# Group statistics of late pieces taken as sums about a reference point on ScalarE and VectorE, added up by TensorE

### Which function is being tuned?

```python
def _gn(v, G=32, eps=1e-05):
    g = v.reshape(B_, H_, W_, G, C_ // G)
    m = jnp.mean(g, axis=(1, 2, 4), keepdims=True)
    s = jnp.var(g, axis=(1, 2, 4), keepdims=True)
    return ((g - m) / jnp.sqrt(s + eps)).reshape(v.shape)

def _L0_conv_ref(x, w_qkv, w_proj, b_proj):
    qkv = (x @ w_qkv.T).reshape(B, T, N, 3, H, hd)
    ...
    attn = jnp.einsum('bhnqd,bhnkd->bhnqk', q, k) * scale
    attn = jnp.where(causal_mask, -jnp.inf, attn)
    attn = jax.nn.softmax(attn, axis=-1)
    out = jnp.einsum('bhnqk,bhnkd->bhnqd', attn, v)
    ...
    return out @ w_proj.T + b_proj

return x + _L0_conv_ref(_gn(x), w_qkv, w_proj, b_proj)
```

### Which lines change?

The last eight pieces are cut a little otherwise. Only pieces 0, 1, 2, 3 and 5 get range statistics. Of pieces 4 and 6, ScalarE takes both sums (of x - ref and of its square); of pieces 7 to 11 VectorE takes the first sum and ScalarE the second. TensorE adds the ranged part's moments, and then each piece's sums, into one bank: two group products a piece, with two 128-wide steps of zeros behind each of the first five. The group sums are read from PSUM directly, without a copy. The zero products ahead of it are three steps of 384 columns (two from the end of piece 3's statistics, one from the end of piece 5's).

```diff
@@ -47,13 +47,21 @@
 
 
 
-PIECE_W = [KC * n for n in BLOCK_N] + [1024, 1024, 512, 512, 480, 432, 384, 336]
+PIECE_W = [KC * n for n in BLOCK_N] + [1024, 1024, 512, 512, 512, 480, 368, 272]
 assert sum(PIECE_W) == KC * N * T
 PIECES = len(PIECE_W)
 PIECE_AT = [sum(PIECE_W[:i]) for i in range(PIECES + 1)]
 STATS_MAX = 512
-STATS = [-(-wide // STATS_MAX) for wide in PIECE_W]
+
+
+RANGED = (0, 1, 2, 3, 5)
+SCALAR_SUMMED = (4, 6)
+SUMMED = SCALAR_SUMMED + (7, 8, 9, 10, 11)
+assert sorted(RANGED + SUMMED) == list(range(PIECES))
+STATS = [-(-wide // STATS_MAX) if i in RANGED else 0 for i, wide in enumerate(PIECE_W)]
 STATS_AT = [sum(STATS[:i]) for i in range(PIECES + 1)]
+SCRAP = max(PIECE_W[i] for i in SUMMED)
+RANGED_SHARE = sum(PIECE_W[i] for i in RANGED) / sum(PIECE_W)
 
 
 
...
@@ -164,10 +168,11 @@
 
         raw = sb("raw", [P, STATS_AT[-1], 6])
         first_mv = sb("first_mv", [P, 2])
-        mvs = [sb(f"mv{i}", [P, 2]) for i in range(2)]
+        mv = sb("mv", [P, 2])
         ref = sb("ref", [P, 1])
-        moments = [sb(f"moments{i}", [P, 3]) for i in range(2)]
-        group = sb("group", [P, 3])
+        below_ref = sb("below_ref", [P, 1])
+        moments = sb("moments", [P, 3])
+        sums = sb("sums", [P, len(SUMMED), 2])
         var = sb("var", [P, 1])
         mean = sb("mean", [P, 1])
         rstd = sb("rstd", [P, 1])
...
@@ -182,7 +187,10 @@
         o_bank = ctx.enter_context(nc.psum_tensor("o_bank", [P, PAIR, 512], F32))
 
         ref_ps = o_bank[:, 0, 0:1]
+
         group_ps = o_bank[:, 1, 0:3]
+
+        scraps = [k_pair[i][:, :, :, :, :].rearrange("p e n s k -> p (e n s k)")[:, 0:2 * SCRAP] for i in range(2)]
 
         def v_of(t):
 
...
@@ -387,17 +397,26 @@
             pe.wait_ge(idle_cleared, 1)
             pe.wait_ge(first_mean, 1)
             over_groups(ref_ps, member, first_mv[:, 0:1], start=True, stop=True).then_inc(ref_summed, 1)
-            for i in AWAKE:
-                pe.wait_ge(raw_done, STATS_AT[i])
-                keep_awake(1)
-            pe.wait_ge(shares_ready, 2)
+            pe.wait_ge(raw_done, STATS_AT[4])
+            keep_awake(2)
+            pe.wait_ge(raw_done, STATS_AT[-1])
+            keep_awake(1)
+            pe.wait_ge(shares_ready, 3)
             pe.wait_ge(moments_ready, 1)
-            over_groups(group_ps, shares[0], moments[0][:, :], start=True, stop=False)
-            pe.wait_ge(raw_done, STATS_AT[-1])
+            over_groups(group_ps, mean_share, moments[:, :], start=True, stop=False)
+            for n, i in enumerate(SUMMED):
+                if i not in SCALAR_SUMMED:
+                    pe.wait_ge(vector_summed, n + 1 - len(SCALAR_SUMMED))
+                    over_groups(group_ps[:, 0:1], off_share, sums[:, n, 0:1], start=False, stop=False)
+                pe.wait_ge(scalar_summed, n + 1 + min(n + 1, len(SCALAR_SUMMED)))
+                if i in SCALAR_SUMMED:
+                    over_groups(group_ps[:, 0:1], off_share, sums[:, n, 0:1], start=False, stop=False)
+                mm = over_groups(group_ps[:, 1:3], sum_share, sums[:, n, :], start=False, stop=i == SUMMED[-1])
+                if i in SUMMED[:-2]:
+                    keep_awake(2, P)
+            mm.then_inc(group_summed, 1)
+            keep_awake(1)
             keep_awake(2, P)
-            pe.wait_ge(moments_ready, 2)
-            over_groups(group_ps, shares[1], moments[1][:, :], start=False, stop=True).then_inc(group_summed, 1)
-            keep_awake(2)
             for unit in PROLOGUE:
                 product(unit)
 
...
@@ -460,6 +479,20 @@
                 act.wait_ge(x_loaded[b], 16)
                 act.copy(xs[0][:, :, own_tokens(b)], piece(x_all, b)).then_inc(x_hi, 1)
 
+            act.wait_ge(ref_kept, 2)
+            done = 0
+            for n, i in enumerate(SUMMED):
+                act.wait_ge(x_loaded[i], 16)
+                src = x_all[:, PIECE_AT[i]:PIECE_AT[i + 1]]
+                for column, function in enumerate((ACT.Identity, ACT.Square)):
+                    if column or i in SCALAR_SUMMED:
+                        at = SCRAP * (done % 2)
+                        wait(act, scalar_summed, done - 1)
+                        done += 1
+                        act.activation(scraps[0][:, at:at + PIECE_W[i]], src, function, bias=below_ref[:, :],
+                                       accum_out=sums[:, n, column:column + 1]).then_inc(scalar_summed, 1)
+
+            act.wait_ge(scalar_summed, done)
             act.wait_ge(rstd_ready, 1)
             for kind, k, at in W_STEPS:
                 n = KINDS.index(kind)
...
@@ -553,28 +586,40 @@
                     dve.bn_stats(raw[:, STATS_AT[i] + n, :], x_all[:, at:at + wide // parts]).then_inc(raw_done, 1)
 
             def aggregate(dst, parts, done):
-                dve.wait_ge(raw_done, parts.stop)
-                dve.bn_aggr(dst[:, :], raw[:, parts, :].rearrange("p i e -> p (i e)")).then_inc(done, 1)
-
-            def take_moments(i, parts, eps):
-
-                mv, to = mvs[i], moments[i]
-                aggregate(mv, parts, aggregated)
-                dve.wait_ge(aggregated, i + 1)
-                dve.tensor_tensor(to[:, 0:1], mv[:, 0:1], ref[:, :], ALU.subtract).then_inc(moments_step, 1)
-                dve.tensor_tensor(to[:, 1:2], ref[:, :], mv[:, 0:1], ALU.subtract).then_inc(moments_step, 1)
-                if eps:
-                    dve.tensor_scalar(mv[:, 1:2], mv[:, 1:2], eps, None, ALU.add).then_inc(moments_step, 1)
-                dve.wait_ge(moments_step, 3 if i == 0 else 5)
-                dve.scalar_tensor_tensor(to[:, 2:3], to[:, 0:1], to[:, 0:1], mv[:, 1:2], ALU.mult, ALU.add).then_inc(moments_ready, 1)
+                dve.wait_ge(raw_done, parts)
+                dve.bn_aggr(dst[:, :], raw[:, 0:parts, :].rearrange("p i e -> p (i e)")).then_inc(done, 1)
+
+            def keep_ref():
+                dve.wait_ge(ref_summed, 1)
+                dve.tensor_scalar(below_ref[:, :], ref_ps, -1.0, None, ALU.mult).then_inc(ref_kept, 1)
+                dve.tensor_copy(ref[:, :], ref_ps).then_inc(ref_kept, 1)
+
+            def take_moments():
+
+                dve.wait_ge(ref_kept, 2)
+                aggregate(mv, STATS_AT[-1], aggregated)
+                dve.wait_ge(aggregated, 1)
+                dve.tensor_tensor(moments[:, 0:1], ref[:, :], mv[:, 0:1], ALU.subtract).then_inc(moments_step, 1)
+                dve.tensor_tensor(moments[:, 1:2], mv[:, 0:1], ref[:, :], ALU.subtract).then_inc(moments_step, 1)
+                dve.tensor_scalar(mv[:, 1:2], mv[:, 1:2], EPS / RANGED_SHARE, None, ALU.add).then_inc(moments_step, 1)
+                dve.wait_ge(moments_step, 3)
+                dve.scalar_tensor_tensor(moments[:, 2:3], moments[:, 0:1], moments[:, 0:1], mv[:, 1:2],
+                                         ALU.mult, ALU.add).then_inc(moments_ready, 1)
+
+            def sum_distance(n):
+                i, done = SUMMED[n], n - len(SCALAR_SUMMED)
+                at = SCRAP * (done % 2)
+                wait(dve, vector_summed, done - 1)
+                dve.tensor_scalar(scraps[1][:, at:at + PIECE_W[i]], x_all[:, PIECE_AT[i]:PIECE_AT[i + 1]], ref[:, :], None,
+                                  ALU.subtract, ALU.add, accum_out=sums[:, n, 0:1]).then_inc(vector_summed, 1)
 
             def split_mean():
 
                 hi, lo = (e[:, :, 0:BIAS_N] for e in xs)
                 wide = mean[:, :].unsqueeze(2).to_broadcast([P, KC, BIAS_N])
+                dve.wait_ge(group_step, 1)
+                dve.tensor_copy(hi, wide).then_inc(group_step, 1)
                 dve.wait_ge(group_step, 2)
-                dve.tensor_copy(hi, wide).then_inc(group_step, 1)
-                dve.wait_ge(group_step, 3)
                 dve.tensor_tensor(lo, wide, hi, ALU.subtract).then_inc(mean_split, 1)
 
 
...
@@ -584,24 +629,21 @@
                 for slot in range(PAIR):
                     dve.memset(parity[T * q:T * q + T, slot:slot + 1], float(q % PAIR == slot)).then_inc(parity_ready, 1)
 
-            for i in range(PIECES):
+            for i in RANGED:
                 dve.wait_ge(x_loaded[i], 16)
                 local_stats(i)
                 if i == 0:
-                    aggregate(first_mv, slice(0, STATS[0]), first_mean)
-                if i == NB:
-                    dve.wait_ge(ref_summed, 1)
-                    dve.tensor_copy(ref[:, :], ref_ps).then_inc(ref_kept, 1)
-                if STATS_AT[i + 1] == EARLY:
-                    dve.wait_ge(ref_kept, 1)
-                    take_moments(0, slice(0, EARLY), EPS / EARLY_SHARE)
-            take_moments(1, slice(EARLY, STATS_AT[-1]), None)
+                    aggregate(first_mv, STATS[0], first_mean)
+                if i == 2:
+                    keep_ref()
+            take_moments()
+            for n in range(len(SCALAR_SUMMED), len(SUMMED)):
+                dve.wait_ge(x_loaded[SUMMED[n]], 16)
+                sum_distance(n)
 
             dve.wait_ge(group_summed, 1)
```

(19 more changed lines are left out.)

### What does the profiler show before the change?

The page is one execution under the profiler, slowest core; times in us unless marked ns, Lnnn a source line. Parts: engine busy times, 40 slices in busy tenths (PEclk is TensorE's granted clock), DMA queues, the critical chain, the costliest instruction groups (busy, mean ns, idle before and its releaser), DMA issues.

```text
span 127.8 us, 3878 instructions; the slowest of 8 cores (125.1 to 127.8 us)
## 1 busy us (share of the span) xinstructions
PE 108.1 (85%) x1655; PEld 96.8 (76%) x1655; DVE 73.0 (57%) x164; ACT 51.4 (40%) x92; POOL 60.5 (47%) x63
## 2 busy tenths in 40 slices
PE   0010199999999997999999999999999999999990
PEld 0010145599988986999999899999898988997990
DVE  1086999388023739173738282828276869867242
ACT  4064300299566376336563526563431312122000
POOL 7459930310002777877374645454546455670000
PEclk9999999999999999999999999999999999999999
DMA  3999999900000000000000000000000031004053
GB/s 78 226 289 299 315 315 348 346 32 0 5 0 15 0 5 0 8 0 5 0 5 0 5 0 8 0 5 0 5 0 5 0 151 39 8 1 188 35 218 132
DMA packets 3377, 9.88 MB, mean 77 GB/s; under 512 B 512, under 2 KB 1440, under 8 KB 3360
## 3 DMA queue, kind: packets, MB, share of 16 engines
q1 hardware_dynamic: 3360, 9.64, 23.2%
HBM read 7.18 MB, written 2.41 MB: 75 GB/s over the span
## 4 chain that ended last, share of the span: by engine, by line
PE 82%; DMA 8%; DVE 4%; issue 1%; ACT 1%; SPq 1%; POOL 0%
PE acc L343 31%; PE acc L338 18%; PE acc L340 14%; DMA x_all<-in_x 8%; PE o_bank L374 7%; PE acc L383 6%; PE s_bank L356 6%; DVE raw L553 2%; SPq L277 1%; DVE pT_pair L515 1%; DVE x_all L528 1%; POOL rstd L682 0%; ACT oT_hi L454 0%; ACT x_all L429 0%; ACT w_hi L467 0%
## 5 line engine op out<-in xcount | busy, mean ns | idle before, releaser
L639 POOL TENSOR_TENSOR probs<-probs,peak 128x384 f32<-128x384 f32 (+1 forms) x13 | 10.8, 832 | 32.2 <-DVE peak L498 32.2
L646 POOL TENSOR_TENSOR p_pair<-probs,inv_pair 128x768 f32<-128x768 f32 (+1 forms) x13 | 19.3, 1482 | 8.3 <-DVE inv_pair L507 5.9
L496 DVE TENSOR_TENSOR probs<-s_bank,mask 128x384 f32<-128x384 f32 (+1 forms) x13 | 7.2, 556 | 23.6 <-PE s_bank L356 23.6
L343 PE MATMUL acc<-x_hi,w_hi 128*128 128x384 f32 (+2 forms) x72 | 17.2, 346 | 1.1 <-ACT x_all L429 0.8
L343 PE MATMUL acc<-x_hi,w_lo 128*128 128x384 f32 (+2 forms) x72 | 16.9, 342 | 0.0
L343 PE MATMUL acc<-x_lo,w_hi 128*128 128x384 f32 (+2 forms) x72 | 16.8, 341 | 0.0
L438 ACT ACTIVATE k_pair<-acc,k_bias,parity 128x384 f32<-128x384 f32 (+1 forms) x24 | 14.7, 673 | 4.7 <-PE acc L343 4.7
L553 DVE BATCH_NORM_STATS2 raw<-x_all 128x6 f32<-128x384 f32 (+5 forms) x22 | 12.0, 595 | 6.5 <-DMA x_all<-in_x 6.5
L383 PE MATMUL acc<-p_pair 128*128 128x384 f32 (+1 forms) x20 | 9.5, 625 | 6.8 <-DVE raw L553 6.8
L652 POOL TENSOR_TENSOR x_all<-x_all,v_bias 128x384 f32<-128x384 f32 (+1 forms) x13 | 13.2, 1015 | 3.0 <-ACT x_all L429 3.0
L343 PEld LDWEIGHTS acc<-x_hi,w_hi 128*128 128x128 f32 x72 | 12.9, 188 | 2.3 <-ACT x_all L429 1.1
(11 more groups left out here) (63 smaller groups left out, 178.5 us busy)
## 6 DMA issues: line engine op xcount, KB each, us to landing
w_raw<-in_w SPq DMA_DIRECT2D x4, 576.0 KB, 14.3
x_all<-in_x SPq DMA_DIRECT2D x3, 576.0 KB, 7.5
out<-x_all SPq DMA_DIRECT2D x3, 576.0 KB, 2.8
x_all<-in_x SPq DMA_DIRECT2D x2, 512.0 KB, 11.5
x_all<-in_x SPq DMA_DIRECT2D x1, 624.0 KB, 10.6
out<-x_all SPq DMA_DIRECT2D x3, 208.0 KB, 2.0
x_all<-in_x SPq DMA_DIRECT2D x2, 256.0 KB, 12.4
x_all<-in_x SPq DMA_DIRECT2D x1, 240.0 KB, 12.5
```

Of the source, the lines that this page charges most:

```text
L343: mm = pe.matmul(dst, ws[wi][:, KINDS.index(kind), k, e * P:(e + 1) * P], xs[xi][:, k, last - n:last], **flags)
L639: pool.tensor_tensor(p, p, peak[0:n, t % 2, :].unsqueeze(2).to_broadcast([n, H, T]), ALU.subtract).then_inc(shifted, 1)
L646: pool.tensor_tensor(p_pair[t % 2][0:n], probs[t % 2][0:n].unsqueeze(2).to_broadcast([n, H, PAIR, T]), inv_pair[0:n, t % 2].unsqueeze(3).t ...
```

### How long did it take before?

| what | value |
|---|---|
| time, median of 3 runs | 129.12 us (128.8 to 129.12) |
| the profiled execution's own time; span of its slowest core | 129.64 us; 127.8 us |
| busy over the span: PE, VectorE, ScalarE, GpSimd | 85%, 57%, 40%, 47% |
| chain that ended last, TensorE's share | 82% |
| ScalarE's cast of 128x1152 (x_hi) | 1153 ns |
| ScalarE with 128x384 in (L434) | 581 ns |
| VectorE's range statistics, all forms | 595 ns |
| last piece of x, issue to landing | 13.0 us, issued at about 7.9 us |
| ScalarE idle until rstd | 10.9 us |

### What happened to the run time?

Slower: a run takes 4.3% more time than it did.

| | before | after |
|---|---|---|
| time, median | 129.12 us (128.8 to 129.29) | 134.59 us (134.17 to 135.59) |
| ratio | | 1.043, 95% interval 1.038 to 1.047 |
| spans of the eight cores, profiled run | 125.1 to 127.8 us | 126.5 to 132.9 us |
| first q/k product | 23.75 to 25.40 us | 25.14 to 26.26 us on three cores, 30.25 to 31.18 us on five |

A forecast was written before the change was run, and what follows sets the result against it. Bound: the statistics chain up to the first product. Group sums end near 24.5 us instead of 23.7 us; less the 0.2 us copy, the first product starts 0.6 us later: 129.12 + 0.6 = 129.7 us, range 128.0 to 132.0 us.

The forecast's parts named there:

- how long the slow rate lasts: TensorE's group sums: slower rate for some six microseconds of work, so 0.4 us added for the first pieces.
- 0.4 us for the first pieces: Addition to TensorE's 5.7 us queue of group sums, for first pieces run at its slower rate.
- slow tail: TensorE stays at half rate through the whole sum: two or three microseconds more; slower had chance 0.57 in all.
- The 0.61 us: TensorE's 384-wide steps of zeros: 0.61 us each until late, 0.39 us at the end.
- The six microseconds of slow work: TensorE was at its slower rate for some six microseconds of work, read from the 384-wide steps.
- What bounds the stretch: Statistics chain before the first product: the time moves by as much as that product's start at 25.40 us.
- Data ready early: Statistics on ScalarE and VectorE: five sums follow by about 21.4 us, against 22.7 us for the moments before.
- The length of the queue at the full rate: TensorE's group products and 128-wide steps from about 18.4 us: 0.3 + 5 x 0.92 + 4 x 0.2 = 5.7 us.
- Length as the rival cause: Experiments' rival: only number and length of TensorE's queue steps count; without zeros between the sums, 127 to 128.5 us.

### Why was the prediction wrong?

- **The main cause.** On some of the cores TensorE did not come up from 1.2 GHz before or within the sums, and ran all of them, and the start of its first real products, at that rate. Its queue of group products (the small matrix products that add the sums over partitions) and steps of zeros took 10.5 us there instead of 5.7 us, and the first product came at 30.25 to 31.18 us instead of 25.14 to 26.26 us. The time is that of the slowest core: 134.59 us against 129.12 us. Two things came together. The change left 4.3 to 4.7 us from the first step of zeros to the first group product, where the kernel before had 6.1 to 7.4 us and every core had risen within them. And from there on group products of one to three columns stood among the zeros: in the kernel before, with its statistics untouched, one-column products in the place of two thirds of its zero columns left all eight cores at 1.2 GHz and took 132.53 us, while the same number of zero columns cut into narrower steps took 128.94 us. With two more 384-wide steps ahead of the sums, the changed kernel had every core at 2.4 GHz and took 130.77 us, 3.8 us less than without them.
- **The step that failed: how long the slow rate lasts.** The prediction saw that TensorE runs its early steps at half rate and added 0.4 us for the first pieces. That term is 4.8 us on the slow cores (10.5 less 5.7), and the steps behind the sums and the first products run at half rate as well. It took for granted that the rate would rise within the sums as it had risen within the zeros before. It named the other case, half rate through the whole sum, as a slow tail, and sized it at two or three microseconds, where doubling its own 5.7 us gives nearly six; it happened on 16 of 32 cores in four executions and made the kernel 5.5 us slower. With eight cores the slowest counts: were the cores independent, a chance of a quarter for each would be nine in ten for the kernel, by this estimate. The variant with one 384-wide step in place of two 128-wide ones between the pieces had 8 of 32 cores behind, at least one in each execution, and was slower still, 137.29 us.
- **A reading that was off.** The 0.61 us that the prediction gave for a 384-wide step is a mean over twelve records of both rates, and a step is two records: 1.28 us at the slow rate, where its weight loads stand 0.64 us apart. The sum did not use it. The six microseconds of slow work that it read from the same rows are right for that core, and the change left less than that ahead of the sums, so by its own rows 0.4 us was too little.
- **What bounds the stretch** was right: the first product's start moved, and the time with it. Between the two groups of cores of one run the first product is 5.0 us apart on average and the span 5.6 us; the first products at half rate are in the rest.
- **Data ready early** was right: the last sum was read out at 21.3 us, against the 21.4 us of the prediction and 22.7 us for the last moments before. The gain of 1.3 us was lost as the queue of TensorE ends later at either rate.
- **The length of the queue at the full rate** was nearly right: 5.7 us by the prediction's sum, 5.5 us on the slowest core of the variant with two more steps ahead, and 5.7 us on core 0 of the changed kernel, whose first two group products were still slow. On the three quick cores the first product came 1.0, 0.6 and 0.9 us later than on the same cores before, where 0.6 us was forecast. Had all cores been quick, the forecast would have been near; no run of exactly that is there, since the run with every core up also had 2.5 us of extra steps.
- **Length as the rival cause** fell: taking out all zeros between the sums, 5.0 us of work on a slow core (5 x 0.99), gave 132.37 us, not the 127 to 128.5 us that the data would allow, and putting two steps more in ahead of the sums made the kernel faster.
- **What the steps between are for.** Without them the cores that had risen fell back: on core 0 the granted clock went from 1.00 to 0.50 at about 20.5 us, with TensorE shown busy throughout. With four steps ahead and none between, all cores started the sums at the full rate, all had fallen by the first product or during it (five within the last group products, three 1.8 to 2.2 us behind them), and the kernel took 130.72 us. So with these steps between the higher rate held; they were not seen to bring it.
- **Why some cores and not others** stays open. In the kernel before, with zeros alone in the queue, the rise came from about 3.4 to 6.6 us after the first step, by the distances of the weight loads on five cores. In the changed kernel it was not the cores with the longer stretch of zeros that rose: the quick ones had 4.34 to 4.43 us, the slow ones 4.46 to 4.67 us. A pause does not explain it either: four of the slow cores waited 0.17 to 0.31 us for the third step and no quick one did, but slow core 2 did not wait either, and with no steps between, core 0 had pauses of 0.42 and 0.24 us and rose. The Trainium skill, "TensorE: Matmul & The Clock Gate", section "What's actually happening", says that the gate's observation is not started by the kernel, so that the point of the rise varies from run to run. The traces agree that it varies, but by 3.2 us between cores, where the page gives half a microsecond either way. That this alone sorts the cores is argued and not shown.
- **What else is not shown.** The one-column products in the kernel before also took the place of zero columns, so whether their presence or the missing columns kept the rate down is not told apart. The nearest run is the one with 384-wide steps between, where one core stayed at half rate from 18 to 32 us with 384 columns of zeros behind each of the first five pieces' sums: there the zeros were more and wider than in the changed kernel, and the rate did not come up either.

### What carries over to other kernels?

Work that is placed where zeros brought TensorE's clock up is not neutral: in these runs a few tiny products with full weight loads among the zeros left it at half rate. Look at the distances between equal steps on every core, not only the slowest, and bring the clock up with an unbroken stretch before tiny products begin; then keep zeros among them. On eight cores, size that stretch for the unluckiest core. And count it as a cost: the best variants of this change, 130.72 and 130.77 us, were still about 1% slower than the kernel before.

### What did the hardware show beyond expectation?

- The granted clock in the records read 1.00 from 18 to 29 us on core 6 of the changed kernel, while each step took twice its full-rate time. A fall was recorded (0.50 in the variant without steps between, and 1.00 again from 28 us on), a rise that never came was not. The distances between equal instructions are the safer measure. The Trainium skill, "TensorE: Matmul & The Clock Gate", section "Seeing it yourself", warns that the gate's events in traces are not to be fully trusted; by core 6, the trace agrees.
- Being busy did not hold the rate: without steps between, TensorE was shown busy 2.00 of 2.00 us from 20 to 22 us, with group products alone up to 22.2 us, while its clock fell. In that run it had been idle for 0.24 us before the first of them; with four steps ahead it had not, on core 2, and the clock fell at about 22.5 us all the same.
- ScalarE's sum costs a second instruction, 0.19 us each, half hidden: a 128x512 square with its sum came every 0.70 us (17.35, 18.06, 18.76 us on core 6). VectorE's first sum of as many elements came every 0.66 us (18.16, 18.82, 19.49 us), with a read-out of 0.08 us.
